# A four-layer graph network on one core: half chunks on TensorE and rests in the plan of the second gate stage

## Chip, core and metric

One core of a Trainium2 chip runs one program. The metric is the device time of one execution in microseconds, of which the median of several runs is given. TensorE, VectorE, ScalarE, GpSimd and SyncE each have an instruction queue of their own and wait for each other on semaphores; all copies from memory are issued by SyncE.

## What is computed

Four layers over 256 nodes of 768 features, in float32. Each is a graph part plus a mix part, then a feed-forward part. The change touches layer 0 above all:

```
def _rgcn(x, W_rel, W_root, bias, src, dst, etype): ...
def _gate(h, q, Wg, bg, Wq, bq):
    hg = einsum('bnf,gf->bng', h3, Wg[:, :F])
    qg = einsum('blf,gf->blg', q, Wg[:, F:]) + bg
    attn = sigmoid(hg[:, :, None, :] + qg[:, None, :, :])
    qi = einsum('bnlf,blf->bnf', attn, q)
    alpha = sigmoid(h3 @ Wq[:, :F].T + qi @ Wq[:, F:].T + bq)
    return alpha * tanh(qi) + (1 - alpha) * h3
h = relu(_rgcn(x, ...)); h = _gate(h, ...)
h = relu(_rgcn(h, ...)); h = _gate(h, ...)
...
y = linear_attention(layer_norm(x), qkv, proj)      # q and k through elu + 1
x = x + y
h = gelu(layer_norm(x) @ fc1_w + fc1_b) @ fc2_w + fc2_b
```

There are B = 8 graphs of 32 nodes, L = 64 queries for each, F = 768.

## The kernel before

The work is written as **stages**, each a class with one generator for each engine (t TensorE, v VectorE, a ScalarE, p GpSimd, s and l SyncE). A generator issues instructions and yields a planned time. `side_by_side` (L258 on) merges the generators of two **lanes**, one engine at a time: it always advances the lane whose planned time is least. Nothing else sets the order on an engine's queue. `Stage.time` times the lane's `pace` says when the lane's next stage may begin; a pace over 1 thins the lane's work out. Loads of weight panels (l) run 12 us ahead of the plan (`PANEL_LEAD`).

In layer 0 the graph lane and the mix lane run side by side. The graph lane has the relational convolution, then the **gate stage** `GateSum`, twice (gate 1 and gate 2). A gate stage has 48 **units**, 8 graphs by 6 feature blocks. A unit is four **gate matmuls** (L1005, 128x512, one for each of the banks 0 to 3), four sigmoids from them on ScalarE (L1041), a product with the queries split between GpSimd (L1070) and VectorE (L1106), and a sum on VectorE (L1088). The stationary operand of a graph's 24 gate matmuls is a **gate stack**, put together by six copies on SyncE (L987 to L994); there are two stacks in turn. Three buffers hold the sigmoids, so ScalarE can be three units ahead of VectorE's sums. The mix lane fills the time between units:

- gate 1: `LinearTiles` (three query tiles of two chunks, L542), `EluFeatures` (q, two groups of three chunks, L423, drained by relu L1187, exp L1188 and VectorE L1196), `EluTokens` (key, four chunks, L496, drained by L1215, L1234, L1235, L1225), `LinearTokens` (value), the attention states, the projection, a layer norm;
- gate 2: four `LinearFeatures` (fc1, eight **groups** of three chunks, L423, banks 4 to 6, gelu L2488), one `LinearTokens` (fc2, sixteen chunks, L496).

A **chunk** is six matmuls into one bank, with 256 or 384 columns; a group is 18 matmuls and its three banks are drained together in fc1. sigmoid, exp and gelu lie in different function tables of ScalarE, and each change of table is an `ACT_TABLE_LOAD`, which stands in the queue ahead of the function. A gate matmul first waits until its bank's last sigmoid is through (`fill`), and so does a group's first matmul with its bank's gelu.

Plan numbers: `GATE_UNIT = (3.6, 3.3)` us for a unit of gate 1 and 2, `GATE_PACE = (1.35, 1.3)` for the mix lane beside them. `LinearFeatures.t`, `LinearTokens.t` and `LinearTiles.t` yield once for each chunk (`yield self.chunk`, `yield 4 * 6 * COLS / 2400`), `GateSum.t` and `GateSum.a` once for each unit.

## Time and profile before

| | |
|---|---|
| median of three runs | 1797.18 us (1794.49 to 1797.65) |
| profiled execution: its time / its span | 1796.67 us / 1794.5 us |
| TensorE busy | 1541.6 us, 86% |
| VectorE busy | 990.1 us, 55% |
| ScalarE busy | 501.7 us, 28% |
| GpSimd busy | 521.1 us, 29% |
| mean granted TensorE clock | 0.904 of full speed |
| gate 1, first gate matmul to last sum | 171.1 to 397.6 us |
| gate 2, the same | 525.1 to 742.7 us |

Busy time is what an engine spends in instructions, over the whole span; matmuls are pipelined, and their ends are modelled. Each float32 matmul of the program shows as two in the trace, so a chunk is a group of x12 there.

### The profile page before, as it was taken

Reading aid. Unit: us, or ns where it says so; the run is one execution under the profiler, and the core shown is the slowest. Engines: PE = TensorE matmul, PEld = TensorE weight load, DVE = VectorE, ACT = ScalarE, POOL = GpSimd, SP = SyncE. Lnnn points to the kernel's source line nnn. Section 1 sums busy time; section 2 is a strip of 40 time slices with the busy share of each in tenths; the row PEclk is TensorE's granted clock in tenths of the full one; section 3 lists DMA queues with packets and bytes.
Section 4 is the critical chain, followed back from the end, with each engine's and each line's share of the span. In section 5 each row is a group of like instructions: output and inputs, shape, how many; then the busy total and the mean of one; then the engine's idle time right before and its main releaser. Section 6 shows DMA issues by size and latency. Waiting matters only on the chain. (4 is left out here: it accounts for less than half of the span.)

```text
span 1794.5 us, 16721 instructions
## 1 busy us (share of the span) xinstructions
PE 1541.6 (86%) x6491; PEld 1135.6 (63%) x6495; DVE 990.1 (55%) x1570; ACT 501.7 (28%) x903; POOL 521.1 (29%) x158
## 2 busy tenths in 40 slices
PE   6997978979998889979998959969977888678898
PEld 3584645546766655769976847645746657456675
DVE  5521769881018489674435543743277746775325
ACT  0011784540028555344300022200121211321112
POOL 0000767860018478457500033000025100000320
PEclk9998998869999799989998679989978889779899
DMA  4424122404434135263403042033161014101300
GB/s 168 161 90 142 42 90 71 141 27 139 165 101 131 63 114 193 93 237 138 160 17 141 1 176 97 31 140 137 53 246 36 1 39 176 62 0 67 146 0 18
DMA packets 30462, 181.71 MB, mean 101 GB/s; under 512 B 4640, under 2 KB 5152, under 8 KB 13736
## 3 DMA queue, kind: packets, MB, share of 16 engines
q1 hardware_dynamic: 30384, 180.64, 28.0%
q8 instruction: 52, 0.85, 0.2%
q14 instruction: 26, 0.21, 0.0%
HBM read 167.25 MB, written 0.79 MB: 94 GB/s over the span
## 5 line engine op out<-in xcount | busy, mean ns | idle before, releaser
L496 PE MATMUL bank<-panel,arena 128*128 128x384 f32 x1392 | 468.5, 493 | 8.6 <-ACT arena L2488 4.6
L1070 POOL TENSOR_TENSOR arena<-arena 128x1536 f32<-128x1536 f32 (+1 forms) x96 | 322.2, 3374 | 317.0 <-ACT arena L1041 317.0
L496 PEld LDWEIGHTS bank<-panel,arena 128*128 128x128 f32 x1392 | 266.8, 193 | 188.1 <-issue 7.8
L423 PE MATMUL bank<-arena,panel 128*128 128x256 f32 x1116 | 265.4, 394 | 19.3 <-ACT arena L2488 14.9
L423 PEld LDWEIGHTS bank<-arena,panel 128*128 128x128 f32 x1116 | 219.1, 198 | 57.3 <-issue 13.3
L1041 ACT ACTIVATE arena<-bank 128x512 f32<-128x512 f32 x384 | 196.7, 613 | 149.5 <-PE bank L1005 124.1
L1088 DVE TENSOR_REDUCE arena<-arena 128x32 f32<-128x2048 f32 x96 | 219.4, 2286 | 4.3 <-POOL arena L1070 1.1
L641 POOL TENSOR_TENSOR small_g<-small_g,exponents 128x2 f32<-128x2 f32 (+1 forms) x12 | 15.3, 1275 | 642.6 <-DVE small_g L697 631.4
L1005 PE MATMUL bank<-gate_pairs,gate_stack 128*128 128x512 f32 x384 | 158.4, 505 | 31.3 <-ACT arena L1041 28.2
L1005 PEld LDWEIGHTS bank<-gate_pairs,gate_stack 128*128 128x128 f32 x384 | 78.5, 207 | 93.2 <-ACT arena L1041 62.4
L1106 DVE TENSOR_TENSOR arena<-arena,bank 128x512 f32<-128x512 f32 (+1 forms) x96 | 71.9, 748 | 99.5 <-ACT arena L1041 96.7
L293 POOL TENSOR_TENSOR later_weight_low<-panel,later_weight_high 128x2304 fp32r<-128x2304 f32 x18 | 93.9, 5225 | 75.5 <-ACT later_weight_high L289 69.4
L2452 DVE COPY arena<-bank 128x384 f32<-128x384 f32 x52 | 28.7, 556 | 145.8 <-PE bank L496 145.7
L2488 ACT ACTIVATE arena<-bank,cols 128x256 f32<-128x256 f32 x51 | 22.4, 472 | 289.6 <-PE bank L2626 202.5
L570 PE MATMUL bank<-ident,arena 128*128 128x128 f32 x156 | 34.8, 393 | 68.4 <-DVE arena L701 65.0
L293 POOL TENSOR_TENSOR weight_low<-panel,weight_high 128x2304 fp32r<-128x2304 f32 x16 | 83.9, 5246 | 24.9 <-ACT weight_high L289 23.4
L289 ACT ACTIVATE later_weight_high<-panel 128x2304 fp32r<-128x2304 f32 x18 | 37.9, 2124 | 150.8 <-PE bank L340 50.5
L570 PEld LDWEIGHTS bank<-ident,arena 128*128 128x128 f32 x156 | 28.0, 205 | 75.8 <-DVE arena L701 69.8
L2022 ACT ACTIVATE arena<-bank,small_g 128x256 f32<-128x256 f32 x28 | 11.7, 470 | 198.6 <-PE bank L1966 153.2
L1698 ACT ACTIVATE arena<-bank,small_m 128x256 f32<-128x256 f32 x72 | 33.4, 470 | 107.7 <-DVE small_m L1670 107.7
L2481 DVE TENSOR_TENSOR arena<-bank,arena 128x384 f32<-128x384 f32 x40 | 21.9, 555 | 73.0 <-PE bank L496 52.8
L338 PE MATMUL bank<-later_weight_high,later_input_high 128*128 128x384 f32 x120 | 43.0, 359 | 15.7 <-issue 11.6
(353 smaller groups left out, 2416.9 us busy)
## 6 DMA issues: line engine op xcount, KB each, us to landing
panel<-in_panels SPq DMA_DIRECT2D x128, 1152.0 KB, 6.3
row_pair<-in_rows SPq DMA_DIRECT2D x15, 384.0 KB, 8.7
row<-in_rows SPq DMA_DIRECT2D x12, 384.0 KB, 6.1
gate_stack<-node_high SPq DMA_DIRECT2D x16, 192.0 KB, 2.8
gate_stack<-node_low SPq DMA_DIRECT2D x16, 192.0 KB, 3.2
gate_stack<-query_high SPq DMA_DIRECT2D x32, 96.0 KB, 2.4
gate_stack<-query_low SPq DMA_DIRECT2D x32, 96.0 KB, 2.2
arena<-in_x SPq DMA_DIRECT2D x2, 768.0 KB, 5.5
```

The costliest lines, as they stand in the source:

```text
L289: act.activation(self.high, self.load.ap, ACT.Copy).then_inc(*self.high_ready.by)
L293: pool.tensor_tensor(self.low, self.load.ap, self.high, ALU.subtract).then_inc(*self.ready.by)
L338: pe.matmul(ps, still[0], moving[0], start=start, stop=False)
L423: mm = pe.matmul(ps, w[:, c, o * P:(o + 1) * P], x[:, c, :], start=start, stop=stop)
L496: mm = pe.matmul(ps, x[:, c, t * P:(t + 1) * P], w[:, c, :], start=start, stop=stop)
L570: mm = pe.transpose(tile.ps[:, t * P:(t + 1) * P], self.x[:, t, c * P:(c + 1) * P], self.k.ident)
L1005: pe.matmul(tile.ps, self.stacks[b % 2][:, h, c * P:(c + 1) * P], self.pairs[:, n * 512:(n + 1) * 512], start=True, stop=True).then_inc(*t ...
L1041: act.activation(z[:, n * NB // 2:(n + 1) * NB // 2, h * LH:(h + 1) * LH], tile.ps.rearrange("p (n l) -> p n l", l=LH), ACT.Sigmoid).then_ ...
L1070: pool.tensor_tensor(z, z, q, ALU.mult).then_inc(*self.multiplied[i].by)
L1088: dve.tensor_reduce(self.out[:, c, b * NB:(b + 1) * NB], z, AX.X, ALU.add).then_inc(*self.summed[i].by)
L1106: self.lane.step("V", dve, dve.tensor_tensor(z, z, q, ALU.mult))
L1698: ins = act.activation(self.probs[i % 3][:, t, :], self.score[i].ps[:, t * N:(t + 1) * N], ACT.Exp, bias=self.nmax[:, i, t:t + 1], scale=s ...
```

## The change

It has four parts. (1) `LinearFeatures`, `LinearTokens` and `LinearTiles` yield after three of a chunk's six matmuls as well, and the gate yields after two of a unit's four gate matmuls and sigmoids: the lanes can now change over at half chunks and half units. This holds in every layer that has two lanes. (2) The first group of the query projection becomes a stage of its own ahead of the query tiles. (3) A rest of 3.0 us stands behind each fc1 group in the plan, on TensorE's side and on that of the drain. (4) The mix lane's pace beside gate 2 goes from 1.3 to 1.1.

```diff
@@ LinearFeatures
+        self.rest = 3.0 if together else 0.0
-        self.time = self.chunk * len(inputs) * chunks + 0.5
+        self.time = self.chunk * len(inputs) * chunks + 0.5 + self.rest * len(self.groups)
@@ LinearFeatures.t (LinearTokens.t and LinearTiles.t likewise, with 2 * 6 * COLS / 2400)
                             mm = pe.matmul(ps, w[:, c, o * P:(o + 1) * P], x[:, c, :], start=start, stop=stop)
+                        if c == 2:
+                            yield self.chunk / 2
...
-                    yield self.chunk
+                    yield self.chunk / 2
                 if i < last:
                     mm.then_inc(*through[i].by)
+            yield self.rest
@@ LinearFeatures.drains
-            yield (len(self.inputs) - 1) * 3 * self.chunk
+            yield (len(self.inputs) - 1) * 3 * self.chunk + (self.rest if g else 0.0)
@@ GateSum.t and GateSum.a
-            yield self.unit_time
+                if h:
+                    yield self.unit_time / 2
@@ EluFeatures
-    def __init__(self, lane, k, inputs, out, bias, after=()):
-        super().__init__(lane, k, inputs, KC, None, "V", after=after)
+    def __init__(self, lane, k, inputs, out, bias, first=0, after=()):
+        super().__init__(lane, k, inputs, 3, None, "V", after=after)
@@ build
-GATE_PACE = (1.35, 1.3)
+GATE_PACE = (1.35, 1.1)
...
         M.pace = GATE_PACE[0]
+        EluFeatures(M, k, [(PANELS["l0_qkv"], fea(a_))], fea(b_), "l0_qb", after=[m_turn.done, graph.done])
         qg_rest = LinearTiles(M, QT, [1, 2, 3], query_panels, plus_row(QG, bg))
         bg.freed = qg_rest.done
         query_ready.update(qg_rest.ready)
-        q = EluFeatures(M, k, [(PANELS["l0_qkv"], fea(a_))], fea(b_), "l0_qb", after=[m_turn.done, graph.done])
+        q = EluFeatures(M, k, [(PANELS["l0_qkv"] + 1, fea(a_))], fea(b_), "l0_qb", first=3)
```

Line numbers below are each kernel's own: of the changed kernel, L424, L500 and L548 are the chunks (before L423, L496, L542), L1013 the gate matmuls (L1005), L1050 the sigmoids (L1041), L1197 and L1198 relu and exp (L1187, L1188).

**TensorE at the start of gate 1.** `x4` of L1005 is one unit. Before, the two chunks of L542 ahead of the first unit use the two query panels:

```order
L542 MATMUL bank<-panel,arena 128x384 x6
L496 MATMUL bank<-panel,arena 128x384 x24
L542 MATMUL bank<-panel,arena 128x384 x12
L1005 MATMUL bank<-gate_pairs,gate_stack 128x512 x4
L542 MATMUL bank<-panel,arena 128x384 x6
L1005 MATMUL bank<-gate_pairs,gate_stack 128x512 x8
```

Now:

```order
L548 MATMUL bank<-panel,arena 128x384 x3
L500 MATMUL bank<-panel,arena 128x384 x24
L424 MATMUL bank<-arena,panel 128x256 x15
L1013 MATMUL bank<-gate_pairs,gate_stack 128x512 x2
L424 MATMUL bank<-arena,panel 128x256 x3
L1013 MATMUL bank<-gate_pairs,gate_stack 128x512 x4
L548 MATMUL bank<-panel,arena 128x384 x3
L1013 MATMUL bank<-gate_pairs,gate_stack 128x512 x2
L548 MATMUL bank<-panel,arena 128x384 x3
L1013 MATMUL bank<-gate_pairs,gate_stack 128x512 x4
```

The first query group (18 matmuls of L424) stands ahead of and around the first two gate matmuls; the first four half chunks of L548 use the first query panel and, behind the twelfth gate matmul, the second. On SyncE's queue the group's panel (L248) moved ahead of the twelve stack copies; the second query panel stays behind them.

**ScalarE at the start of gate 1.** Before, 32 sigmoids, then a relu and an exp with a table load, four sigmoids, and so on six times. Now:

```order
L1197 ACTIVATE arena<-bank,cols 128x256
L1198 ACTIVATE bank<-bank,cols 128x256
L1197 ACTIVATE arena<-bank,cols 128x256
L1198 ACTIVATE bank<-bank,cols 128x256
L1050 ACT_TABLE_LOAD
L1050 ACTIVATE arena<-bank 128x16x32 x4
L1197 ACTIVATE arena<-bank,cols 128x256
L1198 ACT_TABLE_LOAD
L1198 ACTIVATE bank<-bank,cols 128x256
L1050 ACT_TABLE_LOAD
L1050 ACTIVATE arena<-bank 128x16x32 x28
```

Two of the six drains are ahead of the first sigmoid, the third behind the first unit, and the other three further on with a table pair each. The four key drains now have six sigmoids between them, before four or eight in turn.

**TensorE in fc1 of gate 2.** Before, every chunk was followed by one or two units:

```order
L423 MATMUL bank<-arena,panel 128x256 x18
L1005 MATMUL bank<-gate_pairs,gate_stack 128x512 x4
L423 MATMUL bank<-arena,panel 128x256 x6
L1005 MATMUL bank<-gate_pairs,gate_stack 128x512 x4
L423 MATMUL bank<-arena,panel 128x256 x6
L1005 MATMUL bank<-gate_pairs,gate_stack 128x512 x4
L423 MATMUL bank<-arena,panel 128x256 x6
L1005 MATMUL bank<-gate_pairs,gate_stack 128x512 x8
L423 MATMUL bank<-arena,panel 128x256 x6
```

Now, from the last half chunk of the second group to the first of the fourth:

```order
L424 MATMUL bank<-arena,panel 128x256 x3
L1013 MATMUL bank<-gate_pairs,gate_stack 128x512 x6
L424 MATMUL bank<-arena,panel 128x256 x3
L1013 MATMUL bank<-gate_pairs,gate_stack 128x512 x2
L424 MATMUL bank<-arena,panel 128x256 x3
L1013 MATMUL bank<-gate_pairs,gate_stack 128x512 x2
L424 MATMUL bank<-arena,panel 128x256 x6
L1013 MATMUL bank<-gate_pairs,gate_stack 128x512 x2
L424 MATMUL bank<-arena,panel 128x256 x3
L1013 MATMUL bank<-gate_pairs,gate_stack 128x512 x2
L424 MATMUL bank<-arena,panel 128x256 x3
L1013 MATMUL bank<-gate_pairs,gate_stack 128x512 x6
```

Two gate matmuls follow most half chunks, six follow each group's end (four the first group's, eight the last's). On ScalarE the three gelus of a group now stand right behind the sigmoid of the last gate matmul ahead of the group's end, for all eight groups: behind sigmoid 2, 16, 30, 44, 60, 74, 88 and 104 of the stage (before 4, 16, 28, 40, 56, 68, 80 and 92, where the groups ended behind gate matmul 0, 12, 28, 40, 52, 64, 76 and 88).

## Rows read from the trace of the kernel before

**Rows 1.** Span and mean granted TensorE clock of the core.

```profile
core 0: 1794.5 us, clock 0.904
```

**Rows 2.** Busy time by stage: stretch, length, each engine's us (instructions), clock, DMA share, GB/s.

```profile
171.10:397.60 226.50, 190.73 (x590) 119.04 (x588) 185.74 (x172) 140.71 (x250) 168.35 (x49) 0.85 0.23 73
525.10:634.70 109.60, 90.67 (x344) 71.22 (x344) 70.24 (x52) 78.23 (x134) 72.24 (x23) 0.88 0.34 111
634.70:743.00 108.30, 104.69 (x328) 62.43 (x329) 92.30 (x68) 52.90 (x103) 82.27 (x26) 0.98 0.36 124
...
290.00:397.60 107.60, 87.67 (x269) 56.52 (x268) 99.07 (x93) 52.78 (x107) 85.21 (x25) 0.74 0.21 73
```

**Rows 3.** Page, costliest groups: line, engine, count, busy us, mean ns, idle before.

```profile
L1070 POOL TENSOR_TENSOR arena<-arena 128x1536 f32<-128x1536 f32 (+1 forms) x96 | 322.2, 3374 | 317.0 <-ACT arena L1041 317.0
...
L1088 DVE TENSOR_REDUCE arena<-arena 128x32 f32<-128x2048 f32 x96 | 219.4, 2286 | 4.3 <-POOL arena L1070 1.1
```

**Rows 4.** Timeline of SyncE's queue, start of gate 1: start us, us, what.

```profile
119.47 11.35 SPq L248 DMA_DIRECT2D panel<-in_panels  x2
152.37 0.74 SPq L987 DMA_DIRECT2D gate_stack<-node_high  x1
...
160.41 2.24 SPq L248 DMA_DIRECT2D panel<-in_panels  x4
```

**Rows 5.** DMA issues of the page: count, KB each, median us to landing.

```profile
gate_stack<-query_low SPq DMA_DIRECT2D x32, 96.0 KB, 2.2
```

**Rows 6.** Timeline, TensorE, start of gate 1; in brackets the idle before and its releaser.

```profile
149.65 4.03 PE L542 MATMUL bank<-panel,arena 128*128 128x384 f32 x12
...
166.05 5.52 PE L542 MATMUL bank<-panel,arena 128*128 128x384 f32 x12 [12.37 <-DMA panel<-in_panels]
...
171.11 1.38 PE L1005 MATMUL bank<-gate_pairs,gate_stack 128*128 128x512 f32 x4
...
175.90 3.33 PE L1005 MATMUL bank<-gate_pairs,gate_stack 128*128 128x512 f32 x8
```

**Rows 7.** Timeline, ScalarE, one ELU drain, then the first sigmoids of units 14 and 20.

```profile
217.70 0.50 ACT L1187 ACTIVATE arena<-bank,cols 128x256 f32<-128x256 f32 x1
...
218.20 1.28 ACT L1188 ACT_TABLE_LOAD   x1
...
219.50 0.45 ACT L1188 ACTIVATE bank<-bank,cols 128x256 f32<-128x256 f32 x1
...
232.22 2.07 ACT L1041 ACTIVATE arena<-bank 128x512 f32<-128x512 f32 x4
...
265.80 2.07 ACT L1041 ACTIVATE arena<-bank 128x512 f32<-128x512 f32 x4
```

**Rows 8.** Timeline, TensorE, chunks of fc1 and the first of fc2, gate 2.

```profile
529.60 4.40 PE L423 MATMUL bank<-arena,panel 128*128 128x256 f32 x12 [3.33 <-ACT arena L2488]
...
583.27 5.46 PE L423 MATMUL bank<-arena,panel 128*128 128x256 f32 x12 [3.40 <-ACT arena L2488]
...
589.54 2.75 PE L423 MATMUL bank<-arena,panel 128*128 128x256 f32 x12
...
593.06 2.75 PE L423 MATMUL bank<-arena,panel 128*128 128x256 f32 x12
...
600.13 5.46 PE L423 MATMUL bank<-arena,panel 128*128 128x256 f32 x12 [3.40 <-ACT arena L2488]
...
634.75 6.68 PE L496 MATMUL bank<-panel,arena 128*128 128x384 f32 x12 [4.03 <-ACT arena L2488]
```

**Rows 9.** Timeline, ScalarE, the three gelus of one fc1 group.

```profile
556.28 1.20 ACT L2488 ACTIVATE arena<-bank,cols 128x256 f32<-128x256 f32 x3
```

**Rows 10.** Timeline, fc2 of gate 2: ScalarE's sigmoids a round apart, TensorE's last gate matmuls.

```profile
654.65 4.03 ACT L1041 ACTIVATE arena<-bank 128x512 f32<-128x512 f32 x8 [2.73 <-PE bank L1005]
...
666.26 4.03 ACT L1041 ACTIVATE arena<-bank 128x512 f32<-128x512 f32 x8 [2.73 <-PE bank L1005]
...
731.13 3.40 PE L1005 MATMUL bank<-gate_pairs,gate_stack 128*128 128x512 f32 x8
```

More of the change, by code:

```diff
@@ L496, in t @@
                             mm = pe.matmul(ps, x[:, c, t * P:(t + 1) * P], w[:, c, :], start=start, stop=stop)
+                        if c == 2:
+                            yield 2 * 6 * COLS / 2400
                     if i == last:
@@ L502, in t @@
                         mm.then_inc(*tile.filled.by)
-                    yield 4 * 6 * COLS / 2400
+                    yield 2 * 6 * COLS / 2400
                 if i < last:
@@ L543, in t @@
                                stop=(c == KC - 1))
+                if c == 2:
+                    yield 2 * 6 * COLS / 2400
             mm.then_inc(*tile.filled.by)
-            yield 4 * 6 * COLS / 2400
+            yield 2 * 6 * COLS / 2400
     def v(self, dve):
@@ L1042, in a @@
                                tile.ps.rearrange("p (n l) -> p n l", l=LH), ACT.Sigmoid).then_inc(*tile.drained.by)
-            yield self.unit_time
+                if h:
+                    yield self.unit_time / 2
     def nodes(self, i, a, e):
@@ L1174 @@
 class EluFeatures(LinearFeatures):
-    def __init__(self, lane, k, inputs, out, bias, after=()):
-        super().__init__(lane, k, inputs, KC, None, "V", after=after)
-        self.k, self.out, self.bias = k, out, bias
+    def __init__(self, lane, k, inputs, out, bias, first=0, after=()):
+        super().__init__(lane, k, inputs, 3, None, "V", after=after)
+        self.k, self.out, self.bias, self.first = k, out, bias, first
         self.exp = [[lane.mark("A") for _ in tiles] for tiles, _, _ in self.groups]
@@ L1185, in a @@
                 act.wait_ge(*tile.filled.at)
-                c, ps = 3 * g + o, tile.ps[:, 0:N]
+                c, ps = self.first + o, tile.ps[:, 0:N]
                 act.activation(self.out[:, c, :], ps, ACT.Relu, bias=self.k.col(self.bias, c))
@@ L1193, in v @@
                 yield self.chunk
-                x = self.out[:, 3 * g + o, :]
+                x = self.out[:, self.first + o, :]
                 dve.wait_ge(*self.exp[g][o].at)
```

## The prediction

> **What bounds the kernel now.** I read the span and its clock first: 1794.5 us at 0.904 [rows 1]. The profiled execution took 1796.67 us, 2.17 us around the span and 0.51 us under the median of the three runs. Then the busy time by stage [rows 2]. The change works in the two gate stages, 226.5 us (171.1 to 397.6) and 217.6 us (525.1 to 742.7), where the reader should see that no engine is full for long: in the first TensorE is busy 190.7, VectorE 185.7, GpSimd 168.4; in the fc1 part of the second 90.7, 70.2 and 72.2 of 109.6. So waits set the pace. What one of the 48 gate units costs stands in the page [rows 3]: GpSimd 3.37 us, VectorE 2.29 us for the sum alone. By the fuller of the two a unit could pass every 3.2 to 3.5 us; it passes every 226.5/48 = 4.72 and 217.6/48 = 4.53 us.
>
> Four losses are seen. (a) Gate 1 starts late. SyncE issues the twelve gate-stack copies from 152.37 and only behind them, at 160.41, the second query panel [rows 4]; TensorE stands 12.37 us for that panel, runs the next chunk slowly, and gets to its first gate matmul at 171.11 [rows 6], although twelve issues in 8.04 us put the first stack's sixth at 156.4 and such copies land in about 2.2 us [rows 5]: 158.6. (b) The six ELU drains of the query projection interrupt ScalarE's sigmoids, each with two table loads of 1.28 us, a relu of 0.50 and an exp of 0.45 [rows 7]: 3.5 us on top of the unit's four sigmoids (2.0). (c) In the last four fc1 groups the gelus stand a unit behind TensorE's group end, so TensorE waits 3.40 us for a bank and then needs 5.46 us for a chunk that otherwise takes 2.75 [rows 8]; from one such chunk to the next pass 16.86 us for three units. (d) In fc2 two whole chunks go with three units in 11.61 us [rows 10].
>
> Prices used below: a chunk of six matmuls and a unit's four gate matmuls take 4.79 us at 384 columns (171.11 to 175.90 [rows 6]) and 3.52 at 256 (589.54 to 593.06 [rows 8]). The difference, 1.27, is a third of a 384 chunk: 3.82 us, 2.55 at 256, and 0.97 for a unit's gate matmuls with the switch, 0.24 each.
>
> **The change, part by part.** TensorE gets the same instructions in another order, ScalarE loses four table loads.
>
> *Start of gate 1.* The first query group (18 matmuls) moves ahead of the gate, and its panel ahead of the stack copies. Nothing ahead of the first gate matmul waits for the late panel any more; the order shows twelve gate matmuls ahead of its first use. TensorE comes free at 149.65 [rows 6], is done with the group's first 15 matmuls (6.4 us) at 156.0, waits for the stack until about 158.9: 12.2 us earlier than 171.1. Beyond 166.05 the panel is there. Cost of the moved panel issue: some 0.6 us on SyncE while it waits anyway (119 to 130 [rows 4]).
>
> *ELU drains.* Two of six now stand ahead of the first sigmoid and need no table pair (four loads of 1.28 us gone, 5.1 us); the third follows unit 1, so unit 2 starts at about 165.6. Units 2 to 10 have ten half chunks of 1.91 us and 32 gate matmuls, 26.8 us on TensorE; GpSimd needs 9 x 3.37 = 30.3: I take 32. Then three ELU rounds of 5.5 us, 16.4: unit 14 starts at 214.0. Before it was 232.22 [rows 7]. That is 18.2 us, 12.2 of them from the start.
> The Trainium skill (ScalarE: Activation LUTs, What ACT_TABLE_LOAD costs) counts a drain with each switch, 2.66 us in all. By that the four loads would be worth 10.6 us; the rows decide, where exp follows its load at once (1.30 us after its start), and by 1.28 they are worth 5.1.
>
> *Key, value, states, projection of gate 1.* The ratio of chunks to units is as before (pace 1.35). Key: 4 drains in 6 units took 33.6 us (232.22 to 265.80 [rows 7]); with six sigmoids between drains I take 31. From 290 VectorE is busy 99 of 107.6 us [rows 2], so finer slices of TensorE bring nothing there: 0. Gate 1: 18.2 + 2 = 20 us less. Bounds: 14 (key and value lose what the finer order breaks) and 25 (units up to the last key drain at GpSimd's pace).
>
> *fc1 in gate 2.* Now all gelus stand right at the group's end, which removes loss (c). But the rest puts six gate matmuls between two groups, and the fifth needs a bank that ScalarE frees only behind table load, three gelus, table load and one sigmoid. Counted from the group's end T: last sigmoid ends at T; 1.28 + 1.20 + 1.28 [rows 7, 9] gives the next sigmoid at T+3.8, so the fifth gate matmul comes at about T+4.4, the sixth at T+4.9, the next group at T+5.15. The first four ended at T+0.95: TensorE stands 3.5 us. Then 7.65 us of chunks, 8 x 0.24 of gate matmuls and 0.3 for more switches: a round of 15.0 us for a group and 3.5 units, if the clock holds. Such an idle is followed by half clock: after 3.33 us the chunk took 4.40 instead of 2.75, after 3.40 us it took 5.46 [rows 8], so 1.65 to 2.7 us lost, of which a part falls on gate matmuls that wait anyway. I take a round of 15.9 and keep 15.0 and 16.8 as ends. Group 0 ends at about 527.9 (the stack comes 1 us later, as a panel load of 1152 KB now stands ahead of it on SyncE), group 1 at 541.5, then six rounds and 1 us for the two longer ones: 638. Eight gate matmuls (6 us) lead to fc2 at 644, with 28 units issued. Before, fc2 began at 634.75 with 23 [rows 8].
>
> *fc2.* At pace 1.1 the 16 chunks (61.1 us) carry 20 units (19.4) and twice the switches (1.6): 82.1 us, TensorE without waits, as two sigmoids (1.0 us) fit in a half chunk of 1.91. Last gate matmul at 726 against 734.5 (731.13 + 3.40 [rows 10]): 8 us less, ends at 3 and 14 by the ends of the round.
>
> *Elsewhere.* In layers 1 to 3 half chunks trade places with other matmuls; where I counted them ahead of the next dependent step (mix 1) the sum is the same: 0, within 1.5 us.
>
> **Sum:** 1796.67 - 20 - 8 = 1768.7, by the median 1769.2. I say **1769**.
>
> **Rivals.**
> 1. *Forecast:* 20 to 36 us less. Chance 0.55.
> 2. *The rest costs what it brings.* The round comes to 17.5 us or more: 6 x 1.6 = 10 us eaten, gate 2 stays as it is, and only gate 1 gives 14 to 20: 1777 to 1783. For it: [rows 8] show the slow chunk in every such idle. Against: half the slow time falls on waiting gate matmuls. Chance 0.22.
> 3. *No stall.* ScalarE gets to the gelus before the group's end, since two of three tiles are filled earlier, the gap is under 2 us and the clock stays; the round is 13 us: 6 x 2.9 = 17 less again, 1745 to 1760. Against it: the last sigmoid waits for a gate matmul only 1.3 us ahead of T. Chance 0.13.
> 4. *Slower.* The idle at each group's end recurs every round, so TensorE never gets its clock back in fc1. All 18 half-rate matmuls of a group take 15.4 us instead of 7.7, the round 23 us: 6 x 7.1 = 43 us more than forecast, fc2 starts at half clock too, gate 2 is 35 us longer, the kernel at 1812. It decides from a round of about 20.9 us, where both gates' gains are gone. Against: in the last groups of now, with the same idle each 17 us, the chunk after next is back at 2.75 [rows 8]. Chance 0.04.
> The Trainium skill (TensorE: Matmul & The Clock Gate, HAM oscillation) describes a kernel whose every round starts with a wait and runs cold, which would give rival 4's 1812. By that rule the change is wrong as built; the trace so far agrees only for the first chunk of a round.
> 5. *No difference.* The gate is set by VectorE and GpSimd later on, so a head start at 159 is only waited out from 290 on, and fc1's stall cancels fc2. For: VectorE's 92% there. Against: the same units simply come earlier; it has no fixed date to wait for. 1793 to 1800, chance 0.06.
>
> **How the numbers follow.** The forecast's terms give 1769 with 14 to 25 and 3 to 14, that is 1758 to 1780; rival 2 reaches to 1783, rival 3 to 1745. The range 1754 to 1784 takes in case 1, nearly all of case 2 and a half of case 3. About 0.2% (3.6 us) is what a measurement of this kernel tells from no change. Faster: cases 1 to 3 and a part of 5, 0.91; the same 0.045; slower 0.045.
>
> **What would show it.** Start: the first sigmoid of gate 1 near 159.7 instead of 171.8, no wait of TensorE for a panel at 153 to 166. ELU: unit 14 near 214; ScalarE with four table loads less. Gate 1's last reduce near 377. fc1: a TensorE idle of about 3.5 us by an arena drain of ScalarE ahead of gate matmuls, six times, each followed by a slow stretch; rounds of 15 to 17 us; fc2 starting some 118 us after gate 2's first gate matmul instead of 109.6, and lasting 82 instead of 100. Wrong, if TensorE's first gate matmul still waits for a panel, if VectorE's stretch from the states on grows by what the start won, or if a round passes 20 us.

## The result, and the profile after

The changed kernel took 1774.12 us (median of four runs, 1771.73 to 1779.4); the kernel before took 1796.22 us on the same chip (four runs). The ratio is 0.9881 with a 95% interval of 0.9857 to 0.9906: faster by 22 us, where 28 were forecast. The profiled executions say the same: 1774.31 us against 1796.67, spans 1772.5 against 1794.5.

The stages that answer to [rows 2], in the changed kernel (stretch, length, each engine's busy us with its instructions, granted clock, DMA share, GB/s):

```profile
157.30:380.90 223.60, 184.42 (x582) 117.04 (x582) 185.82 (x171) 135.49 (x242) 169.41 (x49) 0.84 0.28 88
509.70:629.80 120.10, 97.08 (x369) 77.83 (x370) 83.03 (x63) 89.05 (x151) 83.11 (x26) 0.88 0.37 119
629.80:720.40 90.60, 90.47 (x308) 59.16 (x307) 74.84 (x56) 45.64 (x87) 70.25 (x22) 0.97 0.36 122
```

Gate 1 is 223.6 us from its first gate matmul to its tanh instead of 226.5, and it also starts 13.8 us earlier. Gate 2 lasts 210.7 to its tanh instead of 217.8. In it the fc1 part has grown from 109.6 to 120.1 and holds 26 units instead of 23; fc2 has shrunk from 108.3 to 90.6, and there TensorE is busy for 90.5 of it. By the profiles the change is 16.7 us ahead at gate 1's tanh, 15.4 at gate 2's first gate matmul, 22.5 at gate 2's tanh and 22.0 at the end: 1.3 us are lost between the gates and 0.5 behind them.

**Start of gate 1.** TensorE's timeline of the changed kernel, answering to [rows 6]; the last numbers in brackets are the idle before and its releaser:

```profile
148.69 6.64 PE L424 MATMUL bank<-arena,panel 128*128 128x256 f32 x30
157.28 0.70 PE L1013 MATMUL bank<-gate_pairs,gate_stack 128*128 128x512 f32 x2 [1.95 <-DMA gate_stack<-query_low]
```

The wait of 12.37 us for a panel is gone; what is left is 1.95 us for the stack's copies. 0.96 of the 13.8 us had come before the gate (the query group starts at 148.69, the chunk there before at 149.65).

**The key projection and the end of the gate.** ScalarE's timeline of the changed kernel, two of the four key drains and the sigmoids around them:

```profile
213.13 1.28 ACT L1244 ACT_TABLE_LOAD   x1
218.07 0.49 ACT L1244 ACTIVATE bank<-arena 128x384 f32<-128x384 f32 x1 [3.66 <-DVE arena L1225]
...
220.31 3.05 ACT L1050 ACTIVATE arena<-bank 128x512 f32<-128x512 f32 x6
223.38 1.28 ACT L1244 ACT_TABLE_LOAD   x1
225.92 0.50 ACT L1244 ACTIVATE bank<-arena 128x384 f32<-128x384 f32 x1 [1.26 <-DVE arena L1225]
```

The exp of a drain waits for VectorE's add of the bias row (L1225), 3.66, 1.26, 3.59 and 1.26 us in the four drains. Before, the same waits were 2.74, 0.28, 2.31 and 0.28; the first of them is

```profile
238.33 0.49 ACT L1234 ACTIVATE bank<-arena 128x384 f32<-128x384 f32 x1 [2.74 <-DVE arena L1215]
```

To see what that does I compared the start of each unit's sum (L1098) with that of before. Units are counted from 0 here; the prediction counts them from 1, so that its unit 14 is unit 13 here. The lead is 12.6 us at unit 0 and 20.3 at units 11 to 13. It falls to 17.2 at unit 14, and to 14.8 at unit 20; at unit 47 it is 16.7. So a head start was won by unit 13, and 3 us were lost at each of two places (a third, from unit 25 to 26, is in the last section). The second is in VectorE's timeline:

```profile
257.40 0.55 DVE L2487 TENSOR_TENSOR arena<-bank,row 128x384 f32<-128x384 f32 x1
257.87 4.07 DVE L1086 TENSOR_TENSOR node_low<-arena,node_high 128x768 fp32r<-128x768 f32 x1
261.86 4.18 DVE L1092 TENSOR_TENSOR query_low<-arena,query_high 128x768 fp32r<-128x768 f32 x1
265.95 0.68 DVE L1116 TENSOR_TENSOR arena<-arena,bank 128x512 f32<-128x512 f32 x1
```

and in GpSimd's and TensorE's over the same stretch:

```profile
247.37 17.85 POOL L1080 TENSOR_TENSOR arena<-arena 128x1536 f32<-128x1536 f32 x5 [3.43 <-ACT arena L1050]
```

```profile
270.11 2.08 PE L1013 MATMUL bank<-gate_pairs,gate_stack 128*128 128x512 f32 x4 [6.44 <-ACT arena L1050]
```

Two subtractions of equal size stand side by side and take 8.2 us, while the last two of GpSimd's five products run; the units behind them come late, and TensorE stands 6.44 us. Before, one of the two took 0.95 us (below).

**fc1 in gate 2.** TensorE's timeline of the changed kernel around the end of one group (525.08), answering to [rows 8], and then ScalarE's:

```profile
523.98 1.46 PE L424 MATMUL bank<-arena,panel 128*128 128x256 f32 x6
525.08 1.28 PE L1013 MATMUL bank<-gate_pairs,gate_stack 128*128 128x512 f32 x4
529.51 1.28 PE L1013 MATMUL bank<-gate_pairs,gate_stack 128*128 128x512 f32 x2 [3.15 <-ACT arena L1050]
530.60 2.43 PE L424 MATMUL bank<-arena,panel 128*128 128x256 f32 x6
...
541.01 1.27 PE L1013 MATMUL bank<-gate_pairs,gate_stack 128*128 128x512 f32 x4
```

```profile
525.05 1.28 ACT L2498 ACT_TABLE_LOAD   x1
526.35 1.21 ACT L2498 ACTIVATE arena<-bank,cols 128x256 f32<-128x256 f32 x3
527.57 1.28 ACT L1050 ACT_TABLE_LOAD   x1
528.86 3.04 ACT L1050 ACTIVATE arena<-bank 128x512 f32<-128x512 f32 x6
```

The gelus stand right at the group's end. Four gate matmuls run, the fifth waits 3.15 us for a bank, and the half chunk behind it takes 2.43 instead of 1.46. Seven such idles of 3.15 to 3.92 us are there; the six rounds from 525.08 to 622.53 are 16.2 us each. fc2 starts at 629.80 and TensorE ends its last gate matmul at 713.28.

### The profile page after: what moved, and what is told of

Same layout as the page of the kernel before. It is cut to its first block and busy times, and to the rows that moved or that the text cites. A ratio compares the mean times of both kernels' runs of the same rounds, so it can differ in the third digit from the quotient of the medians.

```text
span 1772.5 us, 16715 instructions
## 1 busy us (share of the span) xinstructions
PE 1522.1 (86%) x6491; PEld 1132.9 (64%) x6495; DVE 986.0 (56%) x1570; ACT 502.0 (28%) x899; POOL 521.1 (29%) x158
## 5 line engine op out<-in xcount | busy, mean ns | idle before, releaser
L500 PE MATMUL bank<-panel,arena 128*128 128x384 f32 x1392 | 473.2, 493 | 5.4 <-DVE arena L1160 1.5
L500 PEld LDWEIGHTS bank<-panel,arena 128*128 128x128 f32 x1392 | 265.7, 193 | 178.0 <-issue 6.7
L424 PE MATMUL bank<-arena,panel 128*128 128x256 f32 x1116 | 268.3, 392 | 6.5 <-DMA panel<-in_panels 2.5
L424 PEld LDWEIGHTS bank<-arena,panel 128*128 128x128 f32 x1116 | 218.9, 198 | 43.8 <-issue 3.6
L1050 ACT ACTIVATE arena<-bank 128x512 f32<-128x512 f32 x384 | 202.5, 603 | 147.3 <-PE bank L1013 110.4
L1098 DVE TENSOR_REDUCE arena<-arena 128x32 f32<-128x2048 f32 x96 | 219.5, 2286 | 5.0 <-POOL arena L1080 1.7
L1013 PE MATMUL bank<-gate_pairs,gate_stack 128*128 128x512 f32 x384 | 170.9, 536 | 58.1 <-ACT arena L1050 53.0
L1013 PEld LDWEIGHTS bank<-gate_pairs,gate_stack 128*128 128x128 f32 x384 | 80.0, 212 | 110.3 <-ACT arena L1050 62.6
L1116 DVE TENSOR_TENSOR arena<-arena,bank 128x512 f32<-128x512 f32 (+1 forms) x96 | 72.1, 751 | 88.8 <-ACT arena L1050 88.0
```

Of the source, the lines that this page charges most:

```text
L424: mm = pe.matmul(ps, w[:, c, o * P:(o + 1) * P], x[:, c, :], start=start, stop=stop)
L500: mm = pe.matmul(ps, x[:, c, t * P:(t + 1) * P], w[:, c, :], start=start, stop=stop)
L1013: pe.matmul(tile.ps, self.stacks[b % 2][:, h, c * P:(c + 1) * P], self.pairs[:, n * 512:(n + 1) * 512], start=True, stop=True).then_inc(*t ...
L1050: act.activation(z[:, n * NB // 2:(n + 1) * NB // 2, h * LH:(h + 1) * LH], tile.ps.rearrange("p (n l) -> p n l", l=LH), ACT.Sigmoid).then_ ...
L1098: dve.tensor_reduce(self.out[:, c, b * NB:(b + 1) * NB], z, AX.X, ALU.add).then_inc(*self.summed[i].by)
L1116: self.lane.step("V", dve, dve.tensor_tensor(z, z, q, ALU.mult))
```

## The experiments

Kernels differ in both gates, so beside each total stand two lengths from its profiled execution: gate 1 from its first gate matmul to its tanh, and gate 2 from its first gate matmul to the transposes of the next LayerNorm, which also wait for fc2 (a gate that ends early but leaves fc2 behind gains nothing). Ratios are to runs of the kernel before made with each set of experiments (medians 1796.2, 1795.5, 1794.7 and 1795.5 us), with 95% intervals. The lengths are those of one execution each, and some of these lie off their kernel's median: e2's is the slowest of four (1765.2 us), those of e8, e9 and e12 are the fastest (1744.8, 1744.1 and 1763.9).

```
kernel                        us     ratio  interval        gate 1  gate 2
before                        1796.2                        226.5   250.2
changed                       1774.1 0.9881 0.9857..0.9906  223.6   243.8
e1  query group first only    1778.2 0.9897 0.9876..0.9918  220.7   249.0
e2  changed, rest 0, pace 1.3 1758.1 0.9796 0.9766..0.9825  223.4   229.3
e3  rest and pace 1.1 only    1797.8 1.0012 1.0003..1.0022  227.3   241.6
e4  4 gate mm, whole chunk    1757.1 0.9784 0.9770..0.9799  218.7   222.1
e5  changed, rest 0           1762.9 0.9829 0.9810..0.9848  219.2   235.9
e6  changed, pace 1.3         1782.1 0.9934 0.9914..0.9953  219.2   251.6
e7  e4, subtractions apart    1754.4 0.9770 0.9753..0.9786  220.3   223.9
e8  e2, whole units           1755.9 0.9770 0.9738..0.9802  211.5   225.6
e9  e4, whole units in gate 1 1749.4 0.9740 0.9714..0.9767  212.1   222.1
e10 e1, half units            1782.0 0.9924 0.9900..0.9948  227.6   245.2
e11 e9, all chunks halved     1749.5 0.9753 0.9726..0.9781  215.4   223.9
e12 changed, whole units g. 1 1770.7 0.9859 0.9824..0.9894  212.1   241.1
```

My theory after the trace: the query group explains the start, half pieces the rest of gate 1, and in gate 2 the rest may cost what it brings. The rival: the rest and the pace are what gains in gate 2.

### e1: only the query group ahead of the gate

```diff
+        EluFeatures(M, k, [(PANELS["l0_qkv"], fea(a_))], fea(b_), "l0_qb", after=[m_turn.done, graph.done])
         qg_rest = LinearTiles(M, QT, [1, 2, 3], query_panels, plus_row(QG, bg))
...
-        q = EluFeatures(M, k, [(PANELS["l0_qkv"], fea(a_))], fea(b_), "l0_qb", after=[m_turn.done, graph.done])
+        q = EluFeatures(M, k, [(PANELS["l0_qkv"] + 1, fea(a_))], fea(b_), "l0_qb", first=3)
```

> The kernel before with one part of the change: the first query group's 18 matmuls and its panel ahead of gate 1; chunks and units whole, no rest, pace 1.3. Theory: the start's gain is all this part's, so the first gate matmul of gate 1 comes at 157 to 159 instead of 171.1 and gate 1's tanh 12 to 14 us earlier (384 to 386 instead of 397.6), with ELU drains still 4 to 6 rounds of some 5.5 us; total 1782 to 1785. Rival 1: the head start is waited out later in the gate by VectorE (tanh at 391 or later, total 1790 or more). Rival 2: four table loads less add their share, tanh at or before 381 as in the changed kernel, total 1780 or less, so that half chunks bring nothing in gate 1.

The first gate matmul came at 158.98, 12.1 us earlier, and the tanh at 379.7, 17.8 earlier; the units' lead was 11.7 at unit 0 and 17.5 at units 11 to 16, the difference being the ELU drains of [rows 7] that no longer interrupt a unit. That is more than the theory gave and is rival 2: this one part brings as much in gate 1 as the whole change in its profile (16.7), and 17.3 us in the total. Rival 2's other half, that the half pieces bring nothing there, does not follow: e4, e5 and e6 have the changed kernel's instruction order up to gate 2, and their tanh came at 375.9, 375.6 and 376.1, 21.5 to 22.0 us earlier than before. Why one order gives two lengths is in the last section.

### e2 and e3: rest and pace taken out, and rest and pace alone

```diff
-        self.rest = 3.0 if together else 0.0
+        self.rest = 0.0
...
-GATE_PACE = (1.35, 1.1)
+GATE_PACE = (1.35, 1.3)
```

> The changed kernel with rest 0 and gate 2's pace back at 1.3: query group first and half chunks and units stay. Theory: gate 1 as in the changed kernel (tanh at 381), and gate 2 loses the 7 us that the rest and the pace bring: gate 2's tanh at 727 to 729 instead of 720.35, total 1780 to 1782. Rival: half chunks alone carry gate 2's gain, because with groups ending between gate matmuls of half units the gelus stand nearer to the group's end: fc2 ends at 720 to 723, total 1774 to 1777. Another: worse than both, as gelus a unit late meet groups that have no rest: 1785 or more.

> The kernel before with the rest of 3.0 and the pace of 1.1 alone; whole chunks, whole units, and the old order at gate 1. Theory: gate 1 as before (first gate matmul 171.1, tanh at 397.6), gate 2 shorter by some 5 to 8 us as in the changed kernel, total 1788 to 1791. Rival: with whole units (eight gate matmuls between two groups, or four) the stall at the group's end stays or grows, and gate 2 gains nothing or loses: 1795 to 1803.

e2 refuted my theory and went past the rival: 1758.1 us, 16 less than the changed kernel, with intervals apart. TensorE's timeline of e2 over one fc1 group:

```profile
536.56 1.46 PE L424 MATMUL bank<-arena,panel 128*128 128x256 f32 x6
537.66 0.81 PE L1013 MATMUL bank<-gate_pairs,gate_stack 128*128 128x512 f32 x2
539.54 1.53 PE L424 MATMUL bank<-arena,panel 128*128 128x256 f32 x6 [1.07 <-ACT arena L2498]
540.72 0.81 PE L1013 MATMUL bank<-gate_pairs,gate_stack 128*128 128x512 f32 x2
541.37 1.46 PE L424 MATMUL bank<-arena,panel 128*128 128x256 f32 x6
...
549.48 0.81 PE L1013 MATMUL bank<-gate_pairs,gate_stack 128*128 128x512 f32 x2
551.37 1.53 PE L424 MATMUL bank<-arena,panel 128*128 128x256 f32 x6 [1.07 <-ACT arena L2498]
```

Here only two gate matmuls follow a group's end. The next half chunk waits 1.07 us for the first gelu to free its bank, runs at full clock (1.53), and by the time the fifth gate matmul comes ScalarE is back at its sigmoids. The best round is 11.83 us (539.54 to 551.37, with twelve gate matmuls, where the changed kernel's 16.2 hold fourteen or sixteen). Of the eight waits for a gelu three were 1.07 to 1.13 us and five 2.02 to 2.88.

e3 shows the other side: on whole chunks the rest and the pace shorten gate 2 by 8.6 us. But the total did not move (1.0012). In its profile 8.0 us are lost where nothing was changed: gate 2 started 3.4 us later (528.54), and from the transposes on 1023.8 us passed instead of 1019.2. Why, I did not settle. So two edits that each shorten gate 2 do not add: on whole chunks the rest with its pace gains 8.6, on half chunks the two cost 14.5.

### e5 and e6: which of the two costs

```diff
-        self.rest = 3.0 if together else 0.0
+        self.rest = 0.0
```

```diff
-GATE_PACE = (1.35, 1.1)
+GATE_PACE = (1.35, 1.3)
```

> The changed kernel with rest 0 and the pace of 1.1 kept (12 gate matmuls to a group instead of 16). e2, with rest 0 and pace 1.3, had gate 2 13.8 us shorter than the changed kernel (first gate matmul to tanh 196.9 against 210.7). Theory: the rest is the whole of that loss, since its six gate matmuls in a row are what TensorE waits 3.2 us in, seven times; then here gate 2 takes 193 to 200 us, total 1755 to 1762, whatever the pace. Rival: the pace is a part, as with 12 gate matmuls a round is shorter than ScalarE's, and fc2 is left with too many units: gate 2 takes 203 or more, total 1765 or more.

> The changed kernel with the rest of 3.0 kept and the pace at 1.3 (18 gate matmuls to a group, six or eight of them between two groups). Theory (the rest is the loss): gate 2 takes 208 to 215 us as in the changed kernel, idles of 3.2 us by ScalarE's arena drain at the fifth gate matmul behind each group's end, total 1771 to 1780. Rival (the pace of 1.1 is the loss): gate 2 at 197 to 201, total 1758 to 1763.

Neither theory held alone: e5 came out between its theory and its rival (201.3 us to gate 2's tanh, 1762.9), e6 2 us above its theory's total and with the rival's early tanh. Both parts cost something, and they cross. At pace 1.1 the rest costs 7.9 us of gate 2 (235.9 to 243.8), at pace 1.3 22.3 (229.3 to 251.6). Without a rest the pace of 1.1 costs 6.6, with the rest of 3.0 it gains 7.8. In e5 fc1 is through in 87.2 us, but the gate outlasts fc2: fc2's last matmuls start at 669.2, the last gate matmul ends at 695.9, and between them TensorE's gate matmuls wait for ScalarE. In e6 gate 2's tanh came early (196.3 us after its first gate matmul), but fc1 took 133.5 us and fc2's last matmuls start 45 us after the end of the last gate matmul (739.6 against 694.5): the tanh alone would have misled me. That is why the table counts to the LayerNorm.

### e4: a chunk ahead of the fifth gate matmul

```diff
-                        if c == 2:
+                        if c == 2 and not (self.together and o == 0):
                             yield self.chunk / 2
...
-                    yield self.chunk / 2
+                    yield self.chunk if self.together and o == 0 else self.chunk / 2
```

with `self.rest = 1.50` and a pace of 1.2.

> The changed kernel with rest 1.5, pace 1.2, and each fc1 group's first chunk whole, so that four gate matmuls and then a whole chunk stand between a group's end and the fifth gate matmul, the one that waits for ScalarE's gelus (six gate matmuls and no chunk in the changed kernel). Theory: the stall is the time that TensorE has no work for while ScalarE does its 3.8 us of loads and gelus; with a chunk of 2.2 to 2.7 us ahead of the fifth matmul the idle of 3.2 us falls to about 1 us in each of some seven rounds, and the slow half chunk behind it goes: gate 2 is 12 to 18 us shorter, total 1756 to 1763. Rival 1: GpSimd's 3.45 us a unit and VectorE then bound a round of 14 to 16 gate matmuls, so only 5 to 8 us come: 1766 to 1769. Rival 2: the first fc1 matmul of the next group waits for its bank by the gelu, so the idle only moves from the gate matmul to the chunk: within 3 us of the changed kernel.

The total is in the theory's range, 1757.1 us; gate 2 took 222.1, 21.7 less than in the changed kernel, where the theory gave 12 to 18. TensorE's timeline of e9, which has the same plan in gate 2:

```profile
524.26 1.27 PE L1014 MATMUL bank<-gate_pairs,gate_stack 128*128 128x512 f32 x4
526.84 2.83 PE L424 MATMUL bank<-arena,panel 128*128 128x256 f32 x12 [1.31 <-ACT arena L2499]
529.39 0.98 PE L1014 MATMUL bank<-gate_pairs,gate_stack 128*128 128x512 f32 x2
531.10 0.98 PE L1014 MATMUL bank<-gate_pairs,gate_stack 128*128 128x512 f32 x2 [0.72 <-ACT arena L1051]
531.92 2.75 PE L424 MATMUL bank<-arena,panel 128*128 128x256 f32 x12
```

The idle of 3.15 us has become 1.31 at the chunk's bank and 0.72 at a gate matmul, and the chunk of twelve records takes 2.83, hardly over 2.75. The other waits at a chunk's bank in e9's gate 2 were 0.60 to 2.41 us.

### e8 and e10: half chunks or half units

```diff
-                if h:
-                    yield self.unit_time / 2
+                if q == 3:
+                    yield self.unit_time
```

(e8, in both lists of the gate; e10 makes the opposite edit in e1.)

> e2 (rest 0, pace 1.3) with gate units whole again on TensorE and ScalarE, four matmuls and four sigmoids at a time, and chunks still halves. Theory: it is the half units that bring e2's 20 us in gate 2, since they let a group's gelus stand within two gate matmuls of its end, where whole units put them up to a unit late: the wait of 3.4 us ahead of a chunk is back and gate 2 takes 210 to 218 us, total 1772 to 1778. Rival 1: the half chunks bring it; gate 2 at 197 to 201 as in e2, total 1758 to 1762. Rival 2: each brings a part: 203 to 208.

> e1 (the kernel before with the first query group moved) with half units on TensorE and ScalarE, chunks whole, no rest, pace 1.3. Theory: the half chunks are what gains in both gates, and half units are worth nothing or cost: gate 1 takes 220 to 230 us (e1 220.7, e8 with half chunks and whole units 211.5), gate 2 245 to 252 us to the LayerNorm (e1 249.0, e8 225.6), total 1775 to 1785. Rival: either cut alone does it, as both put gelus nearer to a group's end and gate matmuls between fewer others: gate 2 at 226 to 235, total 1756 to 1765.

e8's theory fell: with whole units gate 2 took 225.6 us, even less than with half ones. It is the half chunks. In ScalarE's order the sigmoids and gelus of gate 2 stand as in the kernel before; only TensorE's chunks are cut, and against e1 gate 2 is 23.4 us shorter and gate 1 9.2. With half units the same cut brings 15.9 in gate 2 (e2 against e10). The medians, which hold both gates, say 22.3 and 23.9 us; as e8's profile is its fastest execution and e2's its slowest, gate 2's part lies between 16 and 23. The stages of e8:

```profile
156.30:367.80 211.50, 181.90 (x582) 115.02 (x582) 183.75 (x171) 134.07 (x242) 169.72 (x49) 0.86 0.29 93
495.30:592.80 97.50, 82.66 (x350) 66.45 (x350) 70.05 (x52) 78.20 (x134) 72.05 (x23) 0.98 0.38 124
592.80:688.40 95.60, 95.10 (x327) 61.52 (x328) 92.11 (x68) 53.65 (x103) 82.81 (x26) 1.00 0.42 140
```

Read beside [rows 2]: fc1 has the same 134 activations, but TensorE is busy 82.7 us instead of 90.7, at clock 0.98 instead of 0.88. Of the 12.1 us that fc1 is shorter, 8 are thus matmuls that run faster. The long waits for a gelu did not all go (two of 3.40 and one of 2.74 us stay). The half chunks behind two of these three took 1.53 and 2.20 us for six records, where the twelve of [rows 8] took 5.46 and 6.68; behind the third, twelve took 4.52. Why the clock held here is not shown: e2 has the half chunks and 0.93 over fc1, and e10 has 0.93 with whole ones.

```profile
566.38 1.53 PE L424 MATMUL bank<-arena,panel 128*128 128x256 f32 x6 [3.40 <-ACT arena L2498]
592.81 2.20 PE L500 MATMUL bank<-panel,arena 128*128 128x384 f32 x6 [2.74 <-ACT arena L2498]
```

As much again, 12.7 us, is in fc2, where the clock was 0.98 before already. There two units stood in a row in every round, and eight gate matmuls in a row took 3.40 us, since the second four wait for banks that ScalarE has yet to free, against 1.38 for four alone; two chunks and three units took 11.61 [rows 10]. In e8 each unit has a half or a whole chunk of its own ahead of it and takes 1.38 or 1.39:

```profile
601.94 4.03 PE L500 MATMUL bank<-panel,arena 128*128 128x384 f32 x12
605.51 1.39 PE L1013 MATMUL bank<-gate_pairs,gate_stack 128*128 128x512 f32 x4
...
612.47 4.03 PE L500 MATMUL bank<-panel,arena 128*128 128x384 f32 x12
```

The same round is 10.53 us (601.94 to 612.47), in eight such rounds some 9 us less. e2 and e10 show it again: with half units, half chunks give rounds of 10.50 (612.97 to 623.47), whole chunks of 11.61 (628.34 to 639.95, six gate matmuls in a row).

e10 confirms the rest: half units with whole chunks give 245.2 in gate 2 (249.0 without), and make gate 1 longer, 227.6 against 220.7.

### e7 and e12: the two losses in gate 1

```diff
-            if c == 2 and b == 3:
+            if c == 0 and b == 3:
                 self.round_nodes(act, 1)
...
-            if c == 3 and b == 3:
+            if c == 1 and b == 3:
                 self.split_nodes(dve, 1)
```

> e4 with the second node group's rounding and VectorE's subtraction two units earlier, so that the two subtractions node_low and query_low no longer stand side by side (in the changed kernel 4.07 and 4.18 us one behind the other from 257.87, while GpSimd ran products, and TensorE stood 6.4 us and went to half clock behind it; before, node_low took 0.95 us beside an idle GpSimd). Theory: each subtraction waits for GpSimd's product in progress, whatever its place, but 4 us alone is covered by the units in flight: the idle of 6.4 us falls to under 3 and gate 1's tanh comes 3 to 8 us earlier than with them side by side (368 to 374, where e4 had 375.9 and the changed kernel 380.9); total 1749 to 1755. Rival: the length of a subtraction depends on what it reads, not on GpSimd, or the gate makes it up by its end: tanh at 375 or later, total within 3 us of e4's 1757. GpSimd's share in it is told by the two subtractions' lengths beside its rows: over 3 us where a product of GpSimd runs, 0.95 where none does.

node_low took 0.95 us at its new place and query_low 3.93, TensorE's idle there is 2.38 us instead of 6.44, and unit 20 comes 3.2 us earlier than in the changed kernel. It did not show in the tanh (377.7): from unit 25 to 26 e7 needed 8.75 us, as the changed kernel did, where e4 needed 4.73 (last section). The total is 2.7 us under e4's, whose intervals overlap: the step is shown in the trace, its worth in the total is not.

GpSimd's share in it shows in the kernel before as well. VectorE's two subtractions there, and the GpSimd product beside the second:

```profile
275.76 0.95 DVE L1076 TENSOR_TENSOR node_low<-arena,node_high 128x768 fp32r<-128x768 f32 x1
276.62 4.21 DVE L1082 TENSOR_TENSOR query_low<-arena,query_high 128x768 fp32r<-128x768 f32 x1
```

```profile
276.38 3.63 POOL L1070 TENSOR_TENSOR arena<-arena 128x1536 f32<-128x1536 f32 x1 [1.56 <-ACT arena L1041]
```

The first begins while GpSimd stands idle (274.82 to 276.38); the second begins 0.24 us behind a product's start and ends at 280.83, 0.82 behind its end at 280.01. It is as if it began when the product was over. The Trainium skill (SBUF — State Buffer, SBUF: two separate sides) says that VectorE and GpSimd share a pair of ports under an exclusive lock; a GpSimd operation takes it, and so does one of VectorE that has two SBUF inputs or runs in a two-port mode, and whichever starts first holds it for its whole instruction. The rows agree for the subtractions, which have two SBUF inputs: 0.95 us by itself, 3.9 to 4.2 begun behind a product's start. They agree the other way round too. In e7 node_low began 0.08 us ahead of a product; it took 0.95, and the product 4.21 instead of 3.46:

```profile
250.88 0.95 DVE L1086 TENSOR_TENSOR node_low<-arena,node_high 128x768 fp32r<-128x768 f32 x1
```

```profile
250.96 4.21 POOL L1080 TENSOR_TENSOR arena<-arena 128x1536 f32<-128x1536 f32 x1
```

So e7's theory, that each subtraction waits for the product in progress whatever its place, did not hold for node_low. VectorE's product (L1106, and L1116 in the changed kernel), one operand of which is a PSUM bank, took 0.67 to 0.69 beside the same GpSimd instructions.

e12 is the changed kernel with whole units in gate 1 alone:

```diff
-                if h:
-                    yield self.unit_time / 2
+                if q == 3 or h and self.halves:
+                    yield self.unit_time / (2 if self.halves else 1)
...
+        self.halves = unit_time == GATE_UNIT[1]
```

> The changed kernel with one part undone: gate units whole in gate 1, halves in gate 2, with the rest of 3.0 and the pace of 1.1. Theory: gate 1 takes 211 to 214 us instead of 223.6 (the key projection's drains no longer fall between a unit's halves: from unit 13 to 14 the changed kernel lost 3 us of its lead, and the two subtractions of VectorE no longer both meet a product of GpSimd, 3 us), gate 2 as in the changed kernel, total 1762 to 1767. Rival: the difference between e8 and the others in gate 1 is one of clock in a single execution: total 1770 to 1776.

The trace gives the theory, gate 1 in 212.1 us. In the key drains ScalarE waits 2.50, 0.28, 2.31 and 0.28 us for VectorE instead of 3.66, 1.26, 3.59 and 1.26, one of its rows being

```profile
223.59 0.49 ACT L1245 ACTIVATE bank<-arena 128x384 f32<-128x384 f32 x1 [0.28 <-DVE arena L1226]
```

The lead at unit 14 stays at 22.6, and node_low takes 0.95 us. The median, 1770.7, says only 3.4 less than the changed kernel; the profiled execution was the fastest of four (1763.9 to 1776.4), so the 11 us of the trace are the good end. Five kernels with half units and half chunks in gate 1 besides the changed one had 218.7 to 223.4 us; the four with whole units 211.5 to 215.4. e9, which is e4 with the same edit, is 7.7 us under e4 in the median, with intervals apart; e12's and the changed kernel's overlap. The sign is settled, the size is not better known than 3 to 11 us.

### e9 and e11: a version that beats both

e9 is e4 with e12's edit; e11 is e9 without the whole first chunk.

> e4 with gate units whole in gate 1 alone (half units, rest 1.5, pace 1.2 and each fc1 group's first chunk whole stay in gate 2). e8, with whole units, had gate 1 in 211.5 us from first gate matmul to tanh, against 218.7 to 223.6 in the executions with half units; e4 had gate 2 in 222.1 us from its first gate matmul to the next LayerNorm's transposes, e8 225.6. Theory: the two gains add, gate 1 at 211 to 214, gate 2 at 221 to 224, total 1744 to 1752. Rival: e8's profiled execution was the luckiest of its four (1744.8 against 1755 to 1759), so half units cost gate 1 nothing in the median, and this kernel stands within 3 us of e4: 1754 to 1760.

> e9 with each fc1 group's first chunk in halves again; rest 1.5 and pace 1.2 stay, so between a group's end and the fifth gate matmul stand four gate matmuls and one half chunk. Theory: of the idle of 3.2 us the half chunk of 1.1 to 1.5 us takes its own length only, and an idle of about 2 us at the fifth gate matmul stays in each round: gate 2 takes 228 to 234 us, total 6 to 10 us over e9. Rival: the wait goes to the chunk's bank anyway and is no longer than in e9 (1.0 to 2.4 us): within 3 us of e9.

e9 took 1749.4 us, 0.9740 of the kernel before and some 25 us less than the changed kernel: the gains add as the theory said (212.1 and 222.1), and with their intervals apart the rival, within 3 us of e4, is out. e11 came out the same, 1749.5, gate 2 1.8 us longer: its rival was right, since the idle at the fifth gate matmul is 1.01 us, not 2. So the whole first chunk of e4 is not what counts; cut chunks without the long rest are. Whether a rest of 1.5 at pace 1.2 is better than none at 1.3 is not shown: e4 and e2 are 1 us apart, with intervals that overlap.

## Why the prediction was right, and where it was not

The direction and the case were right: 22 us less, at the lower edge of the forecast's own 20 to 36, and inside the range. Both terms came out smaller, and the account of gate 2 was wrong in its cause; that its term came near is luck.

- **Start of gate 1.** The first gate matmul was forecast at 158.9 and came at 157.28: 12.2 us forecast, 12.1 by e1 alone and 13.8 in the change, 1.0 of it from ahead of the gate. No wait for a panel, as said.
- **ELU drains.** Forecast a lead of 18.2 at the start of the prediction's unit 14, which is unit 13 here; it was 20.3 there. Mis-sized by 2, the units having passed faster than I took. e1 gives 17.5 of it to the query group, so 2.8 to the half pieces. Of e1's 17.5, 5.8 came after unit 0, near the 5.1 that four table loads of 1.28 us make. The Trainium skill's 2.66 us a switch (ScalarE: Activation LUTs, What ACT_TABLE_LOAD costs) would have made it 10.6; the trace does not agree.
- **Key.** The failed step of gate 1: "with six sigmoids between drains I take 31", a gain of 2.6. The same stretch took 36.1 (first sigmoids at about 211.1 and 247.2), 2.5 more than before. I priced ScalarE's own time and not the add of VectorE that its exp waits for: these waits are 9.8 us in the four drains, 5.6 before.
- **From 290 on: 0.** That stretch held, but ahead of it 3.1 us went to the second subtraction meeting a GpSimd product, a cost that the prediction had no term for although the trace of before had the row of 4.21. Gate 1 gave 16.7 to the tanh instead of 20, within the bounds of 14 and 25; the same order gave 18.0 in e2 and 21.5 to 22.0 in e4, e5 and e6, so the gain is not known closer than 16.7 to 22.
- **fc1.** The round was forecast at 15.9 and was 16.2, its idle at 3.5 and was 3.15, fc2 starts 120.1 us after gate 2's first matmul instead of 118. The stall came where it was said, by the releaser that was named.
- **fc2.** 82.1 forecast, 83.5 measured, without waits.
- **Gate 2's cause.** The step that failed is "Now all gelus stand right at the group's end, which removes loss (c)", together with setting the rest against the kernel before only. In e8 the gelus stand where they stood before, and gate 2 is 24.6 us shorter than before (250.2 to 225.6). Half chunks alone bring 16 to 23 us there (e2 against e10, e8 against e1), and the rest with its pace takes 14.5 back (e2). The forecast of 8, for the last gate matmul, came near the measured 5.8 there and 7.1 at the tanh (217.8 to 210.7 us) because the gain and the loss were both left out.
- **Elsewhere: 0, within 1.5 us.** 0.5 us were lost behind gate 2, within that bound; the 1.3 us between the gates had no term.
- **Rivals.** Rival 2 says that the rest costs what it brings, by rounds of 17.5 us or more. Its rounds did not come (16.2), but its sentence holds in another sense: beside half chunks the rest costs more than it brings, and the half chunks paid for it. Rival 3's rounds of 13 us and less were there, by another way than it named: with fewer gate matmuls behind the group's end, and fewer in the round. Rival 4 did not come: half clock stayed with the first half chunks behind each idle. The Trainium skill's rule on HAM oscillation (TensorE: Matmul & The Clock Gate), cited with that rival, has every round start cold. The trace agrees for the start of a round, slow behind six of the seven idles, but not for the rest of it: 0.88 over fc1.

## What to carry to other kernels

A change of several parts should be priced part by part against the whole without it, not only against the kernel before: here one part (a pause that lets a slow drain pass, with its pace) was a remedy for a delay that another part (finer pieces) had already removed, and then only cost. When two engines share a few buffers, put behind a long drain the work that needs none of them, and no more than the free buffers carry of the work that does. Cut the large pieces of the filler stream, so that no more pieces of the bound stream than there are free buffers stand in a row. Cutting the small pieces of the bound stream itself cost some 7 us in gate 1 (e4 against e9), whose partners on other engines wait for whole units, and brought 4 in gate 2 (e10 against e1).

## What the runs showed of the hardware

- **Two clocks and a short hold.** The changed kernel and e4 have the same instructions up to gate 2. In both the granted clock was low behind the idle of 6.4 us (0.59 over 262 to 286), and then it came back at different times. The stretches of the changed kernel and of e4:

```profile
286.00:294.00 8.00, 7.76 (x28) 5.77 (x28) 6.09 (x9) 3.82 (x8) 6.20 (x3) 0.52 0.00 1
```

```profile
286.00:294.00 8.00, 7.95 (x40) 4.92 (x39) 7.56 (x12) 5.23 (x11) 6.96 (x3) 0.96 0.00 1
```

  Unit 26 came 4.05 us earlier in e4, by nothing in the program. Only 1.56 us of this are the slower matmuls. The other 2.49 are one operation of VectorE on 128x2 elements, with one SBUF and one PSUM operand, which takes 0.22 us by itself. In the changed kernel it began 0.76 us behind the start of a GpSimd product and ended with it; in e4 it began 0.15 us ahead of one:

```profile
290.01 2.72 DVE L2693 TENSOR_SCALAR arena<-blocks,bank 128x2 f32<-128x2 f32 x1 [1.88 <-PE bank L1269]
```

```profile
289.25 3.46 POOL L1080 TENSOR_TENSOR arena<-arena 128x1536 f32<-128x1536 f32 x1 [1.66 <-ACT arena L1050]
```

```profile
288.45 0.23 DVE L2693 TENSOR_SCALAR arena<-blocks,bank 128x2 f32<-128x2 f32 x1 [0.34 <-PE bank L1269]
```

```profile
288.60 3.48 POOL L1080 TENSOR_TENSOR arena<-arena 128x1536 f32<-128x1536 f32 x1 [1.04 <-ACT arena L1050]
```

  Whether that operation runs in a two-port mode of the kind that the Trainium skill names no row shows. The executions with half units fall on one side or the other: e5 and e6 as e4 (4.4 and 4.5 us from unit 25 to 26), e2, e7 and e10 as the changed kernel (held 3.16, 2.72 and 2.71 us; 8.7 from unit to unit), e2 although its clock was back by then (0.89 over 286 to 294). So a difference of 1 us in the clock's return becomes one of 4. Runs of one kernel here spread by 4 to 14 us (e8: 1744.8 to 1758.6), so a stage of one profile is no closer than that where such a place lies in it; that holds of this kind explain the whole spread is not shown.
- **An idle of equal length is followed by different clocks.** Behind idles of 3.15 to 3.24 us the next half chunk of six records took 2.43, 2.76, 2.15 or 1.46 us; e8 had 1.53 behind 3.40.
- **A short VectorE operation can take over four times its length beside GpSimd** (0.95 and 4.2 us for a subtraction, 0.22 and up to 3.5 for the operation above), and which it is depends on which of the two starts first. Two in a row met two products. The sums (2.29 us, one SBUF input) were never longer than 2.4.
